# Order of work in the softmax stretch of a graph and expert network: folds, expert banks and graph exponentials at other places in the queues

### What is the reference?

```python
# layer 2, experts (E = 32, H = 32)
logits = xf @ router_w.T + router_b
idx = jnp.argmax(logits, axis=-1)
h = jax.nn.relu(jnp.einsum('nd,ndh->nh', xf, W1[idx]) + b1[idx])
out = jax.nn.relu(jnp.einsum('nh,nhd->nd', h, W2[idx]) + b2[idx])
...
# layer 3, graph attention (cut)
e = jax.nn.leaky_relu(e_struct + e_time, negative_slope=0.2)
alpha = jnp.where((adj >= 1) & (adj <= 5), sel, NEG)
alpha = jax.nn.softmax(alpha, axis=-1)
out = jnp.einsum('bij,bjd->bid', alpha, hidden)
...
# layer 4, causal attention, nh = 4 heads, ne = 4 query experts
scores = jnp.einsum('bnesd,bntd->bnest', q, k) * d ** 0.5 + causal
att = jax.nn.softmax(scores, axis=-1)
qkv = jnp.einsum('bnest,bntd->bnesd', att, v)
...
```

### What was edited?

A pair's first fold is issued two steps before the pair begins instead of in its step 0 (the very first stays at step 0). ScalarE's Relu of an expert chunk (`h`) stands in the list directly behind the matmul of that chunk instead of behind the next one. The leaky step and the exponential of graph tile i stand at the end of round i, not of round i+1. The weights in the list, which place all later units, change by little. No instruction is added or removed.

```diff
+FOLD_AHEAD = 2
...
     p, s = divmod(k, STEPS)
     jobs = []
-    if p < PAIRS and s == 0:
-        jobs += [("fold", p, g, 0) for g in range(2)]
+    for q in (p, p + 1):
+
+        if q < PAIRS and k == (q * STEPS - FOLD_AHEAD if q else 0):
+            jobs += [("fold", q, g, 0) for g in range(2)]
     if p < PAIRS and s == STEPS_0 - 2:
         jobs += [("fold", p, g, 1) for g in range(2)]
...
         for c in range(HC):
             u.append(("pe", ("h", half, c), 1.1))
-            if c >= 1:
-                u.append(("act", ("h", half, c - 1), 0.1))
-        u.append(("act", ("h", half, HC - 1), 0.6))
+            u.append(("act", ("h", half, c), 0.15))
...
-        if 0 <= i - 1 < T:
-            u.append(("dve", ("leaky", i - 1), 1.1))
-            u.append(("act", ("exp", i - 1), 1.0))
+        if i < T:
+            u.append(("dve", ("leaky", i), 1.1))
+            u.append(("act", ("exp", i), 1.0))
```

### What does the profiler show before the change?

How to read it: one execution, slowest core, us unless ns; L and a number is a source line. 1 busy time by engine, 2 the same in 40 slices (tenths; PEclk the granted TensorE clock), 3 DMA queues, 4 the chain that set the end, 5 groups by cost and what they waited for, 6 DMA issues and landing times. The chain is left out here.

```text
span 3987.9 us, 46980 instructions
## 1 busy us (share of the span) xinstructions
PE 2905.5 (73%) x14469; PEld 1744.2 (44%) x14488; DVE 2499.9 (63%) x7269; ACT 1506.0 (38%) x2960; POOL 1008.7 (25%) x868
## 2 busy tenths in 40 slices
PE   0055588877887688868887788768887898798334
PEld 0033435454455345544554445434554455454223
DVE  6546657756675747765775667574775365554688
ACT  0413234542454235523453245423452355255111
POOL 5434231213212411223111322240221000100455
PEclk9977789988998688979998889869897999799556
DMA  5544333224321513133222333150412020200220
GB/s 117 85 64 91 86 48 71 51 45 86 67 54 18 107 21 96 26 88 49 69 49 63 69 67 56 29 103 12 98 27 59 16 69 12 64 17 16 53 63 21
DMA packets 176536, 229.51 MB, mean 58 GB/s; under 512 B 41084, under 2 KB 132778, under 8 KB 176234
## 3 DMA queue, kind: packets, MB, share of 16 engines
q1 hardware_dynamic: 140256, 173.10, 15.7%
q0 software_dynamic: 23168, 47.49, 12.5%
q10 hardware_dynamic: 12810, 5.38, 0.5%
HBM read 137.76 MB, written 25.17 MB: 41 GB/s over the span
## 5 line engine op out<-in xcount | busy, mean ns | idle before, releaser
L1156 ACT ACTIVATE probs<-pc 128x512 f32<-128x512 f32 (+3 forms) x1536 | 736.3, 492 | 1237.9 <-PE acc L1022 621.6
L799 POOL DMA_INDIRECT feats<-table,idx x684 | 675.4, 987 | 1667.7 <-DVE agg L1463 1200.7
L1520 DVE CUSTOM_DVE_ANT_0 ring_m<-ring_m,mask_max 128x128 f32<-128x128 f32 (+3 forms) x1024 | 498.7, 498 | 555.2 <-PE ring_m L966 541.3
L1006 PE MATMUL pc<-qs,ks 128*128 128x512 f32 (+3 forms) x1536 | 685.5, 454 | 108.9 <-ACT qs L1133 80.8
L966 PE MATMUL ring_m<-ks,qs 96*128 96x512 f32 (+3 forms) x1536 | 630.1, 443 | 140.4 <-issue 62.1
L1022 PE MATMUL acc<-probs,values 128*64 128x512 f32 (+3 forms) x3072 | 623.8, 530 | 0.0
L1524 DVE TENSOR_REDUCE mrow<-ring_m 128x1 f32<-128x512 f32 x512 | 351.0, 686 | 258.2 <-PE ring_m L966 244.4
L1006 PEld LDWEIGHTS pc<-qs,ks 128*128 128x128 f32 x1536 | 304.9, 199 | 355.9 <-ACT probs L1156 173.1
L966 PEld LDWEIGHTS ring_m<-ks,qs 96*128 96x128 f32 x1536 | 329.3, 221 | 225.0 <-DVE mrow L1520 91.5
L832 POOL TENSOR_TENSOR outs<-outs,pad 128x1024 f32<-128x1024 f32 x32 | 68.1, 2129 | 998.4 <-DVE outs L1555 998.2
L1022 PEld LDWEIGHTS acc<-probs,values 128*64 128x64 f32 x3072 | 197.7, 144 | 275.4 <-issue 229.4
(11 more groups left out here) (282 smaller groups left out, 4543.5 us busy)
## 6 DMA issues: line engine op xcount, KB each, us to landing
adj<-in_adj SPq DMA_DIRECT2D x128, 512.0 KB, 4.8
qs<-parts_h SPq DMA_DIRECT2D x192, 128.0 KB
qs<-probs SPq DMA_DIRECT2D x96, 128.0 KB
qs<-parts_l SPq DMA_DIRECT2D x96, 128.0 KB
feats<-table,idx POOLq DMA_INDIRECT x684, 5.2
x_d<-x SPq DMA_DIRECT2D x16, 512.0 KB, 3.9
ks<-parts_h SPq DMA_DIRECT2D x64, 128.0 KB, 2.5
x<-in_x SPq DMA_DIRECT2D x9, 512.0 KB, 5.0
```

The source lines that it names most:

```text
L799: nc.gpsimd.indirect_dma_start((feats_odd if odd else feats)[h][:, slot - h * HALF[0], :], None, table[0:TROWS, :] if opening else table[: ...
L1006: last = nc.tensor.matmul(pc[k % 2][:, 0:w], ks[:, n, cols(j)], qs[p // 2 % 2][:, n, s0:s0 + w], start=True, stop=not own)
L1156: nc.scalar.activation(probs[k % PROBS][:, 0:w], pc[k % 2][:, 0:w], ACT.Exp, scale=SCALE).then_inc(pr_ready, 1)
L1520: nc.vector.tensor_tensor_reduce(out=src[:, 0:w], in0=src[:, 0:w], in1=mask_max[:, HALF_N - w:], scale=1.0, scalar=-3.4e38, op0=ALU.add, o ...
```

### How fast was the old version?

| | |
|---|---|
| median of 3 runs | 3999.99 us (3962.36 to 4003.59) |
| profiled execution | 3989.55 us, span 3987.9 us |
| mean granted TensorE clock | 0.856 |
| PE busy | 2905.5 us (73%) |
| DVE busy | 2499.9 us (63%) |
| ACT busy | 1506.0 us (38%) |
| POOL busy | 1008.7 us (25%) |

### What happened to the run time?

Run time went down by 4.4%.

The changed kernel takes 3809.70 us (median of 4, 3803.34 to 3824.86) against 3994.74 us of before (median of 4): ratio 0.9556, 95% interval 0.9495 to 0.9618, so 4.4% or 185 us faster. The profiled span went from 3987.9 to 3801.7 us.

The account below looks back on a forecast made before the run. No engine was taken as full, so TensorE's waits, in fixed-order queues, set the price. Fold 45, banks 40 and graph exponential 38 us made 123, cut to 80: 4000 - 80 = 3920 us, range 3845 to 4015.

Parts of the forecast that it names:

- the banks' term: Expert banks: TensorE waited 83.1 us for the Relu emptying one of two banks; half credited, 40 us.
- The fold's term: Pair starts: nearly all of 80.8 us of waits in 64 starts hidden, 33 us lost to VectorE; net about 45 us.
- The graph exponential's term: Graph tiles: transposes waited 77.1 us for the exponential; issued a round earlier, half credited, 38 us.
- the way to a slower kernel which the prediction gave: ScalarE and TensorE queues wait for VectorE: 22 late folds (90 us), 56 graph exponentials (84 us); about 4060 us.
- Keeping two thirds of the sum: Whole sum: engines waiting for each other pass gaps on, so 123 us was cut to 80 us.

### Why was the prediction too small?

The direction was right, the size was not: it said 3920 us with a range down to 3845, and the kernel took 3809.70 us.

**Main cause.** About three quarters of the gain comes from the Relu that empties an expert's PSUM bank. With that one move alone, and every later unit left in its slot, the kernel took 0.9662 of the time before (0.9608 to 0.9716), which is 135 us less by the ratio and 141 us by the medians (3855.31 against 3996.28 us); the stretch from the first expert matmul to the graph units went from 1018.6 to 885.4 us over seven bodies. Before, a finished chunk waited 6.15 us on average for its Relu, in the timeline shown behind softmax exponentials that waited for TensorE, while TensorE, with two banks, waited for that Relu: the two engines held each other up at 78 of the 112 chunks. With the Relu listed behind its own matmul a chunk waited 1.93 us, and no expert matmul of the seven bodies waited for a Relu.

**The step that failed: the banks' term.** The prediction took the 83.1 us that TensorE waited for the Relu and credited half of it, 40 us, because other ScalarE work still stood ahead; alone it measured about 135 us. In fact nearly all of that wait went, and more with it. From the first to the last expert matmul the run with the Relu moved alone and the old weights shrank from 624.9 to 504.1 us, by 120.8 us. TensorE's idle time there fell from 98.6 to 30.3 us (by 68.3), and its busy time, for the same matmuls, from 526.3 to 473.7 us (by 52.6). The second part was not in the sum at all: the granted clock of that stretch, averaged over the seven bodies by their length, rose from 0.902 to 0.967 of full speed. It was 0.89 to 0.91 in the four traces with the Relu at its old place, and 0.96 to 0.97 in the four with the new one. In the trace a pair of 512-column float32 matmuls took 1.12 us or 2.08 us, which are TensorE's two levels, 2.4 and 1.2 GHz, and a slow pair came behind gaps of 1.27, 1.41 and 1.09 us. So the gaps cost their own length and, on average over the seven bodies, 0.8 us more for every 1 us of idle that went (52.6 beside 68.3 us). Two things limit this figure. Of the 122.0 us that the trace has at the lower level in that stretch before (33.1 with the Relu moved), 33.3 (16.0) had begun ahead of the first expert matmul; and one body of seven, idle for 15.0 us like the others, stayed at a clock of 1.00. The Trainium skill, "TensorE: Matmul & The Clock Gate", section "A second HAM failure mode: psum-queue depth-cycling", describes such a loss for a bf16 kernel: short idle times between groups of matmuls that cycle through PSUM banks make the clock go back and forth between its two levels. The trace agrees in six bodies of seven, where the clock fell inside the experts before (to a mean of 0.84 to 0.93), and not in the one that stayed at 1.00.

**The fold's term was near, in part by luck.** The prediction took 80.8 us of waits, gave 33 us back to VectorE and kept about 45 us; with the fold moved alone the kernel took 0.9865 of the time before (0.9825 to 0.9905), about 54 us less. The 33 us were worked out from 22 waits for the row maxima, a count that takes weight loads and matmuls apart. Of the matmuls there were 8 waits, 9.3 us, each at the first pair of a body, whose fold the change leaves in place. With the fold moved alone they were 22, 16.6 us (with weight loads 49 and 40.8 us). So less came back there than the 33 us, and other waits grew that the prediction did not name: for the softmax exponential from 23.1 to 41.6 us, and for a bank behind GpSimd's multiplication from 24.9 to 40.1 us. The start that the prediction showed, 3.25 us, was also the longest of 64; their mean was 1.26 us. In the last body, where neither experts nor graph run beside the softmax steps, the wait for the copies went from 7.9 to 0.7 us with the whole change and the 192 exponentials took 216.8 us instead of 217.7: there the gap that closed was nearly all taken up by other waits.

**The graph exponential's term had the wrong sign.** The prediction credited half of 77.1 us, as if all of it lay beside the softmax steps. But 44.4 us of it, 8 waits, lay between 343 and 428 us, ahead of the first softmax step, where the first batch's graph runs by itself; with this part alone they vanished, and that graph took 105.0 us instead of 102.8. Alone, this part made the kernel slower by 0.8% (1.0052 to 1.0111), about 32 us. In the graph stretches of the seven bodies 32.6 us of TensorE's waits for the exponential went; its waits for the row maxima grew there by 38.0 us, those for the update of `x` by 21.0 and those for the fold's copies by 9.2 us. That fits the way to a slower kernel which the prediction gave, engines held up behind VectorE, in this part alone (its sum does not come out: 90 and 84 us of new waits make 174, yet its slower kernel takes 4060 instead of 4000 us). Why these waits grew is not shown. One reading is that VectorE's leaky step, now earlier, stands in the list ahead of work that frees TensorE's banks; another is the place of the other graph units, most of which by the list come 2 to 3 softmax steps later. No run parts the two. With the fold beside it the loss is not seen (0.9848 for both, 0.9865 for the fold), and on top of the other two parts it is worth 0.4% or nothing (0.9556 against 0.9597, with overlapping intervals); that stays open.

**Keeping two thirds of the sum was wrong as well.** The prediction cut its 123 us to 80 on the ground that engines pass gaps on. Banks and fold together measured 0.9597, the product of the two alone, 0.9598: of these two nothing was lost in the sum. That the two figures agree so closely is in part luck, since the loss that came with the weights lies in the banks' ratio and not in that of both.

**What nobody had priced: the weights.** The changed list also lowered the sum of the Relus' weights, from 1.3 to 1.2 for each half, and so moved 15 other units by one softmax step, 8 of the graph's 144 among them. With the Relus' part alone and these weights the graph stretch was 57.7 us longer, 1368.8 instead of 1311.1 us; with the old weights it was 1306.7 us, and with the new weights and the fold ahead 1314.6 us. So the fold also takes away a loss that comes with the weights. Which of the units makes that loss, and whether old weights with the fold would be better still, was not tried.

### What carries over to other kernels?

Where two PSUM banks go round between two engines that both work in order, look at how long a full bank waits for its reader, not only at how long the writer idles: here the reader came 6.15 us after the writer's end on average, and listing it right behind its producer gave 3.4% by itself. Price a gap on TensorE by its length and by the matmul durations behind it, which the trace shows at both levels of the clock. And a wait that vanishes under one releaser's name is a gain only once the others have not grown: sum the idle time and the busy time of the stretch, or time one part alone.

### What did the runs show of the hardware?

I had not expected that gaps of about 1 us at most expert chunks (70.6 us in 73 waits) would go with so much of TensorE's clock: in the expert stretch the busy time of the same matmuls was 526.3 us at a mean granted clock of 0.902 with them and 473.7 us at 0.967 with most of them gone. The same was seen the other way: in the graph stretch of the run with the Relus moved alone and new weights, where TensorE's idle time rose from 160.8 to 193.0 us, the mean clock fell from 0.952 to 0.926 and the busy time rose from 1150.3 to 1175.8 us. Idle time does not settle it alone: one body's experts, idle for 15.0 of 83.0 us, ran at a clock of 1.00.
